# Splitting two 127-row loads of x into transfers of 112 and 15 rows

**Profiler page.** The page is one execution under the profiler, slowest core; times in us unless marked ns, Lnnn a source line. Parts: engine busy times, 40 slices in busy tenths (PEclk is TensorE's granted clock), DMA queues, the critical chain, the costliest instruction groups (busy, mean ns, idle before and its releaser), DMA issues.

```text
span 902.0 us, 16733 instructions
## 1 busy us (share of the span) xinstructions
PE 775.3 (86%) x5700; PEld 610.0 (68%) x5700; DVE 593.2 (66%) x1562; ACT 477.7 (53%) x901; POOL 377.7 (42%) x431
## 2 busy tenths in 40 slices
PE   4775789898988979797997979798997979799876
PEld 2665668685867758585876758585776858587543
DVE  5664686666775757666685757667585766577644
ACT  1243246475636556464645646464655547475626
POOL 1356354352617255362706345261716445270301
PEclk9785899998998989899998989899999999999979
DMA  4520617162351607154161717244161715333420
GB/s 146 150 52 8 128 25 131 28 119 53 76 89 42 113 24 131 40 97 74 57 99 34 129 25 122 50 84 82 41 114 33 128 32 107 64 72 48 87 31 24
DMA packets 83467, 67.43 MB, mean 75 GB/s; under 512 B 28268, under 2 KB 76712, under 8 KB 83384
## 3 DMA queue, kind: packets, MB, share of 16 engines
q1 hardware_dynamic: 83384, 66.37, 37.4%
HBM read 49.56 MB, written 16.78 MB: 74 GB/s over the span
## 4 chain that ended last, share of the span: by engine, by line
PE 51%; issue 25%; DVE 7%; ACT 6%; POOL 5%; SPq 3%; DMA 3%; POOLq 0%; ACTq 0%; DVEq 0%
PE bank L610 45%; PE bank L712 4%; POOL dn L546 2%; DMA ks<-qk_parts 2%; ACT y L867 2%; DVE nm L1016 2%; PE bank L705 2%; ACT pts L909 1%; SPq L460 1%; ACT act_h L835 1%; DVE acc L1145 1%; POOL acc L600 1%; DMA bv_bc<-in_L_ffn_b_gate 1%; DVE ks L1058 1%; SPq L423 1%
## 5 line engine op out<-in xcount | busy, mean ns | idle before, releaser
L1016 DVE TENSOR_REDUCE nm<-bank 128x2 f32<-128x512 f32 x256 | 173.1, 686 | 155.9 <-PE bank L610 155.3
L909 ACT ACTIVATE pts<-bank 128x512 f32<-128x512 f32 x256 | 144.2, 598 | 96.7 <-PE bank L610 94.8
L610 PE MATMUL bank<-wex_h,z_h 128*128 128x512 f32 x256 | 116.3, 454 | 1.6 <-DVE acc L1160 1.6
L610 PE MATMUL bank<-ks,qs 96*128 96x256 bf16 x512 | 98.5, 294 | 13.6 <-DMA ks<-qk_parts 12.4
L610 PE MATMUL bank<-wex_l,z_h 128*128 128x512 f32 x256 | 105.3, 411 | 0.0
L610 PE MATMUL bank<-wex_h,z_l 128*128 128x512 f32 x256 | 104.8, 409 | 0.0
L610 PE MATMUL bank<-qs,ks 104*128 104x256 bf16 x512 | 91.4, 275 | 1.9 <-ACT qs L905 1.3
L905 ACT ACTIVATE qs<-bank 8x1024 bf16<-8x1024 f32 x64 | 65.0, 1016 | 50.4 <-PE bank L610 49.3
L571 POOL TENSOR_TENSOR hid_l<-gel,hid_h 128x512 fp32r<-128x512 f32 x64 | 82.8, 1294 | 19.5 <-DVE hid_h L1065 19.5
L1065 DVE CAST hid_h<-gel 128x512 fp32r<-128x512 f32 x64 | 66.3, 1036 | 31.8 <-ACT gel L843 31.6
L542 POOL COPY x<-x 128x2 f32<-128x2 f32 x16 | 4.0, 249 | 189.2 <-DMA dn<-in_x 188.4
(11 more groups left out here) (175 smaller groups left out, 1966.2 us busy)
## 6 DMA issues: line engine op xcount, KB each, us to landing
qk_parts<-qk_parts_sb SPq DMA_DIRECT2D x64, 192.0 KB, 2.3
qs<-qk_parts SPq DMA_DIRECT2D x96, 128.0 KB, 4.3
ks<-qk_parts SPq DMA_DIRECT2D x96, 128.0 KB, 7.4
x<-in_x SPq DMA_DIRECT2D x16, 256.0 KB
wraw<-in_L_cond_W SPq DMA_DIRECT2D x64, 64.0 KB, 2.4
out<-acc SPq DMA_DIRECT2D x16, 256.0 KB, 2.4
up<-in_x SPq DMA_DIRECT2D x16, 128.0 KB
dn<-in_x SPq DMA_DIRECT2D x16, 128.0 KB
```

The source lines that it names most:

```text
L610: return pe.matmul(o, l, r, start=start, stop=stop)
L909: nc.scalar.activation(pts[:, (H * s + i) % PTS].rearrange("p a b -> p (a b)"), banks[BANK[s, ("ST", i)]][:], ACT.Exp).then_inc(pts_ready, 1)
L1016: nc.vector.tensor_reduce(nm[:, g % 2, :, q], banks[BANK[s, ("S", i)]][:].rearrange("p (q k) -> p q k", q=NT), AX.X, ALU.max, negate=True) ...
```

**Timings so far.**

| | before |
|---|---|
| time, median of 3 runs | 905.77 us (905.62 to 907.14) |
| the profiled execution's own time | 903.81 us |
| its span in the trace | 902.0 us |
| TensorE matmul busy | 775.3 us (86%) |
| VectorE busy | 593.2 us (66%) |
| ScalarE busy | 477.7 us (53%) |
| GpSimd busy | 377.7 us (42%) |
| granted TensorE clock, mean | 0.927 of full |
| DMA queue that carries the loads, share of 16 engines | 37.4% |
| TensorE's wait for LZ (ACT y), all sequences | 70.1 us in 15 waits |

**Computes.**

```python
yp_y = jnp.pad(y, ((0, 0), (1, 1), (0, 0)), mode='reflect')
lap_y = (yp_y[:, :-2, :] - 2.0 * y + yp_y[:, 2:, :]) / (dy * dy)
du_dt = zX * lap_x + zY * lap_y + zR * y * (1.0 - y)
# then
x = x + ffn(du_dt)                          # quantized weights, gelu, low-rank terms
h = layernorm(x + adapter(x, language)) * gamma + beta
x = x + attention(h) + top2_moe(h)
```

**Modification.** Two of the seven transfers of a sequence's x, those of 127 rows, become pairs. Rows 0 to 126 for `up` go as rows 15 to 126 (112 rows) and rows 0 to 14 (15 rows); rows 129 to 255 for `dn` go as 112 rows and 15 rows as well. The other five, of 128 partitions or of one row, stay. The same bytes land in the same places; GpSimd now counts nine transfers.

```diff
+X_LOADS = 9
...
             def load_x(s):
-                sp.dma_start(x[:, s % 2, :, 1:D + 1], a["x"][s].rearrange("(t p) d -> p t d", p=P)).then_inc(x_loaded, 16)
+
+
                 xs = a["x"][s]
-                sp.dma_start(up[1:P, 0], xs[0:P - 1]).then_inc(x_loaded, 16)
-                sp.dma_start(up[0:1, 0], xs[1:2]).then_inc(x_loaded, 16)
-                sp.dma_start(up[:, 1], xs[P - 1:2 * P - 1]).then_inc(x_loaded, 16)
-                sp.dma_start(dn[:, 0], xs[1:P + 1]).then_inc(x_loaded, 16)
-                sp.dma_start(dn[0:P - 1, 1], xs[P + 1:2 * P]).then_inc(x_loaded, 16)
-                sp.dma_start(dn[P - 1:P, 1], xs[2 * P - 2:2 * P - 1]).then_inc(x_loaded, 16)
+                for dst, src in ((x[:, s % 2, :, 1:D + 1], xs.rearrange("(t p) d -> p t d", p=P)),
+                                 (up[16:P, 0], xs[15:P - 1]), (up[1:16, 0], xs[0:15]), (up[0:1, 0], xs[1:2]),
+                                 (up[:, 1], xs[P - 1:2 * P - 1]),
+                                 (dn[:, 0], xs[1:P + 1]),
+                                 (dn[0:P - 16, 1], xs[P + 1:2 * P - 15]), (dn[P - 16:P - 1, 1], xs[2 * P - 15:2 * P]),
+                                 (dn[P - 1:P, 1], xs[2 * P - 2:2 * P - 1])):
+                    sp.dma_start(dst, src).then_inc(x_loaded, 16)
...
                 if kind == "SU":
-                    pool.wait_ge(x_loaded, 16 * 7 * (s + 1))
+                    pool.wait_ge(x_loaded, 16 * X_LOADS * (s + 1))
```

**Estimate beforehand.** TensorE sets the time, except for a wait on x's load each round. 70 us of waiting plus 28 of half-clock work make 98, less about 10 given back: about 88 us saved, so 818 us, between 800 and 848.

**Effect.** The kernel now needs 9.1% less time.

| | before | after |
|---|---|---|
| time, median | 905.69 us (899.19 to 907.14, 4 runs) | 821.50 us (820.07 to 824.97, 4 runs) |
| span of the profiled execution | 902.0 us | 819.9 us |
| TensorE matmul busy | 775.3 us | 748.7 us |
| TensorE without a matmul (span less busy) | 126.7 us | 71.2 us |
| granted TensorE clock, mean | 0.927 | 0.967 |

The ratio is 0.9089 (0.9036 to 0.9141): 84 us faster by the medians, 82.1 us by the spans of the two traces. Of these 82.1 us, 55.5 are idle time of TensorE that has gone and 26.6 are matmul time that the same 5,700 matmuls no longer take.

A forecast was written before the change was run, and what follows sets the result against it.

The forecast's parts named there:

- the row count of 127 made the trickle: From 414 to 424 us, two 127-row transfers each run on a single engine: DMA share 0.07, 23 GB/s.
- divide evenly over 16 engines: 112 rows spread over 16 engines; the 230 KB left at 414 us take under 2 us at 142 GB/s.
- the load lay on TensorE's path: GpSimd, ScalarE's W, then LZ wait for x; TensorE idles 5.21 us in this round, 70.1 us in 15 rounds.
- The sum: Over the whole kernel, 70 us of waiting plus 28 of clock, 98 together, less about 10 given back: about 88 us.
- The wait, 70 us: TensorE's idling once a round behind the load of x, 70.1 us in 15 rounds, goes.
- The clock, 28 us: After each wait, 3.9 us of work runs at half clock; about 1.9 us a round saved, 28 us.
- 10 us given back: With the pause gone, other engines have less time to catch up, so later waits grow by about 10 us.
- the split of z ahead of the attention's QK products: The later wait on TensorE expected to grow above all, within the about 10 us given back.
- as soon as its input allows: LZ, no longer held behind W, starts near 421 us; y's transposes are ready at about 422.5.
- W was to be done 3 us after x was there: In the round shown, x is there near 416 us and ScalarE's W done near 419.
- The strongest way to the other side: A full queue makes the trickle; two more issues a sequence delay landing, 12 us, 918 us; slower given 0.02.

**Why the prediction was right.**

The prediction was 818 us (800 to 848), faster; measured 821.5 us. The main cause of the outcome: before the change each of the two transfers of 127 rows ran on about one of the 16 DMA engines, at 23 GB/s, x arrived 21.2 us after its first issue in the round shown, and TensorE waited for what came behind it, 70.1 us in all; with 112 and 15 rows x arrives after 11.7 us, and from the second round on that wait is gone but for 0.36 us a round. TensorE idles 55.5 us less, and its matmuls take 26.6 us less.

**That the row count of 127 made the trickle: right.** Shown by two cuts of the same transfers, each with nine transfers. Cut into 113 and 14 rows, the trickle stayed (DMA share 0.07, 23 GB/s), x took 19.5 us and the kernel 895.0 us, 0.994 (0.990 to 0.998) of the time before. Cut into 126 and 1, x took 11.4 us and the kernel 818.5 us. The Trainium skill (DMA: Bandwidth & Descriptors, section "Why a DMA increments its semaphore by 16 and not by 1") says that a transfer is given the largest number of engines, up to 16, that divides the outermost size of both sides, and names 127 partitions as a case that gets one. The runs agree: 113, which no number from 2 to 16 divides, moved at 23 GB/s as 127 did, and 126, which 14 divides, was as fast as 112. The prediction's words, that 112 "divide evenly over 16 engines", were narrower than that: a multiple of 16 is not needed.

**That the load lay on TensorE's path: right.** GpSimd waited for x, ScalarE's operation W for GpSimd, the normalization that writes y (LZ) stood behind W in ScalarE's order, and TensorE's transposes waited for y: 70.1 us in 15 waits before, 11.1 in 14 after. The prediction read the stretch from 414 to 424 us as one trickle; that holds up to 420, and from there loads of weights came beside it (55 and 87 GB/s).

**The sum: 88 us forecast, 84 measured (82.1 by the spans).** It had three terms. The wait, 70 us: it gave 59.0, since the 6.4 us of the first round stayed as they were, whatever the cut of the load, and 4.7 stayed in the other rounds. The clock, 28 us: the matmuls' busy time fell by 26.6 us; behind the wait of the round shown the granted clock was 0.50 before (1.2 of 2.4 GHz), and it is 1.00 after. And 10 us given back: the other waits grew by only 3.5 us, 2.5 of them for the attention's key parts. So the sum came this close partly by luck: the wait was put 11 us too high and what would be given back 6.5 us too high, and the two errors offset each other.

**The step that failed is the reason for the give-back.** I named the split of z ahead of the attention's QK products; TensorE's list of waits after the change has no such entry. I also had LZ start "as soon as its input allows" at the time when its input was ready before, and that input itself moved. W was to be done 3 us after x was there; it was done 6.6 us after (386.98 against 380.38), since other operations stand ahead of W in ScalarE's order, and ScalarE went straight from them to W. GpSimd's multiplication, which W releases, now runs beside nb, the last small operation of the LayerNorm statistics, which takes 0.90 us on average where it took 0.18. With that multiplication held back until nb is written, nb takes 0.15 us, the wait for y falls from 11.1 to 5.6 us and the kernel to 811.4 us, 0.899 of the time before (0.894 to 0.904), against 0.909 (0.904 to 0.914); the two intervals just meet.

**The strongest way to the other side, that a full queue and not the 127-row shape holds the landing, is out.** The queue did stall: before, the issue behind each 127-row transfer took 7.90 and 4.80 us in the round shown. But the stall went with the row count: with 113 and 14 rows the four issues into `up` took 7.66 us and the four into `dn` 5.48, with 126 and 1, as many transfers, they took 1.48 and 1.49.

**What stays open:** with only the transfer into `up` split the kernel took 861.4 us, half of the gain, where I had expected nearly all. GpSimd's sums then fall beside VectorE's LayerNorm chain, some of whose steps take about 1 us instead of 0.16. Holding GpSimd back until the chain ends brought the steps back to 0.16 us, but the kernel took 865.9 us: GpSimd started 3 us later and W with it, and TensorE waited 39.5 us for y, where the collision had cost it 42.1 us of waiting for y and for an accumulation. The collision and the late W cost about the same there, and no run separates them.

**What to carry to other kernels.**

Look at the row count of every transfer: a load of 127 rows, or 113, trickled at 23 GB/s here where 112 or 126 did not, and the trace shows it as a stretch in which the DMA share sits near one engine of 16. For the 127 rows here, cutting off one row was enough. When a load has been made early, look again at what its consumer then runs beside: an engine that starts earlier may meet small operations of another engine, and a wait can then pay: holding GpSimd's multiplication back, by about 0.4 us in most rounds, took the kernel from 821.5 to 811.4 us.

**What the runs showed of the hardware that I had not expected.**

Operations of VectorE on as few as 128x2 elements were held up by GpSimd operations that began just before them, for nearly the whole length of these: a step took 1.20 us instead of 0.15 and ended within 0.01 us of GpSimd's addition, and an operation on 64x256 took 1.48 us instead of 0.42 beside another such addition. Reductions from PSUM did not stretch: the longest of 256 takes 696 ns in the changed kernel and 696 before. The Trainium skill (SBUF — State Buffer, section "Who interferes with whom") says that a VectorE instruction with two inputs in SBUF and a GpSimd instruction that reads SBUF exclude each other, and that the later one waits for the other to finish. These numbers agree.

Leaving out eight of nine transfers a sequence made the kernel slower than the changed one (829.8 us against 821.5), for the most part through such a meeting: TensorE's wait for the held-up operation rose from 2.3 to 8.6 us, 6.3 of the 8.4 us that its span is longer.

After an idle of about the same length ahead of the transposes of y, TensorE's granted clock fell in some rounds and not in others. In the kernel with only `up` split, seven such idles lasted 1.73 to 1.89 us; over the 4 us that follow, the mean granted clock was 1.00 in five of these rounds and 0.62 and 0.68 in two. In the same kernel with GpSimd held back, 13 idles lasted 2.21 to 2.36 us, and the clock was 1.00 in six of these rounds and 0.53 to 0.67 in seven. Two rounds of this last kernel with an idle of 2.21 us, each with its transposes and the 4 us around and behind them:

```profile
267.20 0.66 PE L716 MATMUL bank<-ident,y 128*128 128x128 f32 x4 [2.21 <-ACT y L871]
...
267.00:271.00 4.00, 3.80 (x32) 2.62 (x36) 2.32 (x4) 3.30 (x6) 1.96 (x4) 1.00 0.01 4
```

```profile
409.68 1.12 PE L716 MATMUL bank<-ident,y 128*128 128x128 f32 x4 [2.21 <-ACT y L871]
...
409.00:413.00 4.00, 3.32 (x14) 2.47 (x15) 0.90 (x2) 3.22 (x7) 2.12 (x3) 0.57 0.00 0
```

The length of the idle alone did not decide it in these runs.
